# Two heads through one score matmul, and five matmuls for an expert block's second product: a transformer layer with mixture of experts

**Profile.** How to read it: one execution, slowest core, us unless ns; L and a number is a source line. 1 busy time by engine, 2 the same in 40 slices (tenths; PEclk the granted TensorE clock), 3 DMA queues, 4 the chain that set the end, 5 groups by cost and what they waited for, 6 DMA issues and landing times.

```text
span 951.9 us, 21706 instructions
## 1 busy us (share of the span) xinstructions
PE 801.8 (84%) x6599; PEld 738.6 (78%) x6630; DVE 689.5 (72%) x2256; ACT 484.4 (51%) x1220; POOL 519.5 (55%) x510
## 2 busy tenths in 40 slices
PE   3578999999999999999998731999999999999700
PEld 3467788888888888888887621999999999999700
DVE  4646778889898899889977864666666666666434
ACT  4244555555455554545546432666666666666400
POOL 4132334656556555656556464577777777777700
PEclk9778999999999999999999765999999999999955
DMA  3645664568655775566613567788888888878698
GB/s 128 167 120 150 179 181 123 173 194 229 152 182 177 209 196 163 179 179 193 171 53 128 198 237 233 125 133 131 128 129 129 132 133 128 130 130 132 73 360 349
DMA packets 111963, 157.92 MB, mean 166 GB/s; under 512 B 13067, under 2 KB 94955, under 8 KB 111851
## 3 DMA queue, kind: packets, MB, share of 16 engines
q1 hardware_dynamic: 83963, 115.48, 41.0%
q0 software_dynamic: 26736, 36.85, 24.6%
q10 hardware_dynamic: 1152, 4.19, 1.1%
HBM read 74.52 MB, written 81.43 MB: 164 GB/s over the span
## 4 chain that ended last, share of the span: by engine, by line
PE 61%; DVE 13%; DMA 7%; issue 6%; SPq 4%; POOL 4%; ACT 4%; POOLq 0%; DVEq 0%; ACTq 0%
PE bank L551 39%; PE bank L591 4%; PE bank L635 4%; PE bank L769 3%; PE bank L788 3%; PE bank L619 3%; DMA acc<-acc_scr 2%; SPq L532 2%; PE bank L595 2%; DVE stats L1044 2%; DVE rope_b L1075 2%; ACT probs L875 2%; POOL roped L1427 2%; POOL roped L1425 1%; DMA qk_scr<-ropeds_lo 1%
## 5 line engine op out<-in xcount | busy, mean ns | idle before, releaser
L1483 POOL DMA_INDIRECT acc_scr<-yb,token x143 | 222.2, 1554 | 97.6 <-DMA acc_scr<-yb,token 51.5
L1454 POOL DMA_INDIRECT rows_scr<-xn,rows_of x128 | 133.8, 1045 | 56.8 <-issue 30.8
L551 PE MATMUL bank<-wexp,xbT_hi 128*128 x572 | 151.7, 347 | 0.0
L1089 DVE TENSOR_REDUCE row_max<-bank 128x2 f32<-128x512 f32 (+1 forms) x192 | 128.5, 680 | 19.5 <-PE bank L595 18.2
L875 ACT ACTIVATE probs<-bank 128x512 f32<-128x512 f32 x192 | 110.4, 604 | 31.4 <-PE bank L635 31.1
L551 PE MATMUL bank<-wexp,upT_hi 88*128 x572 | 120.1, 302 | 0.1
L591 PE MATMUL bank<-kst,qst 112*128 112x256 f32 (+1 forms) x512 | 99.1, 299 | 20.0 <-DMA kst<-qk_scr 18.7
L1035 DVE TENSOR_TENSOR xbT_lo<-bank,xbT_hi 128x256 fp32r<-128x256 f32 x143 | 60.7, 424 | 64.6 <-ACT xbT_hi L990 64.6
L635 PE MATMUL bank<-qst,kst 114*128 114x256 f32 (+1 forms) x512 | 95.2, 299 | 13.9 <-ACT probs L875 13.0
L1434 POOL TENSOR_SCALAR_AFFINE_SELECT probs<-probs 128x1024 f32<-128x1024 f32 x64 | 69.9, 1092 | 64.8 <-ACT probs L875 63.7
L591 PEld LDWEIGHTS bank<-kst,qst 112*128 112x128 f32 x512 | 76.5, 199 | 27.8 <-DMA kst<-qk_scr 19.7
(11 more groups left out here) (196 smaller groups left out, 2255.4 us busy)
## 6 DMA issues: line engine op xcount, KB each, us to landing
xb<-rows_scr SPq DMA_DIRECT2D x143, 138.0 KB
qk_scr<-ropeds_hi SPq DMA_DIRECT2D x64, 256.0 KB, 2.5
qst<-qk_scr SPq DMA_DIRECT2D x64, 192.0 KB, 4.2
kst<-qk_scr SPq DMA_DIRECT2D x64, 192.0 KB, 4.2
acc<-acc_scr SPq DMA_DIRECT2D x24, 512.0 KB, 14.3
st<-in_wexp SPq DMA_DIRECT2D x16, 608.0 KB, 6.5
qk_scr<-ropeds_lo SPq DMA_DIRECT2D x32, 256.0 KB, 2.9
acc_scr<-zero SPq DMA_DIRECT2D x10, 768.0 KB, 5.7
```

Source lines behind the costliest of these rows:

```text
L551: ins = e.matmul(region, stationary(s, k), moving(m, k), start=(j == 0), stop=(j == n - 1), skip_group_check=True)
L1089: e.tensor_reduce(row_max[:, half, h:h + n, i], view, AX.X, ALU.max).then_inc(s_max)
L1454: e.indirect_dma_start(rows_scr[:, :], bass.IndirectOffsetOnAxis(ap=rows_of[b % 2][:, i, r:r + 1].bitcast(U32), axis=0), x2[:, i, :], None ...
L1483: e.indirect_dma_start(acc_scr[j % NACC][:, :], bass.IndirectOffsetOnAxis(ap=token[j % NW][:].bitcast(U32), axis=0), yb[j % NYB][:], None, ...
```

**Old kernel.**

| | us |
|---|---|
| median of 3 runs | 958.29 (955.14 to 962.01) |
| profiled execution, its time | 953.67 |
| its span (first to last instruction) | 951.9 |
| PE busy | 801.8 |
| DVE busy | 689.5 |
| POOL busy | 519.5 |
| ACT busy | 484.4 |

**Computes.**

```python
x = L0_attn_x                       # (16, 256, 256), float32
x = x + attention(layernorm(x))     # 16 heads of 16, rotary q and k, causal softmax, @ Wo
x = x + ffn(layernorm(x))

def ffn(x):                         # 4096 tokens of width 256
    scores = softmax(x @ Wg.T)      # 16 experts in 4 groups of 4
    topi = top 4 experts inside the token's best 2 groups
    combine = scores at topi, else 0
    h = silu(x @ W1[e].T) * (x @ W3[e].T)                # width 176, each expert e
    y = sum over e of (h @ W2[e].T) * combine[:, e]
    z = silu(x @ Ws1.T) * (x @ Ws3.T) @ Ws2.T            # shared expert, width 352
    return y + z
```

**Modification.**

1. **Scores.** One matmul now serves heads h and h+4: its moving operand is `q[..., h:h+5:4, ...]`, two heads side by side. A unit against key tile 0 is one matmul of 512 columns (two of 256 before), a unit against key tile 1 is two of 256 (four of 128 before). Heads are regrouped for this, with the columns of Wqkv for v and the rows of Wo permuted on the host.
2. **Shared expert.** The width of 352 is padded to 384 and cut into three slices of 128 in place of four of 88. `turn_hid` makes one transpose for f=0 and two for f=1 (two and two before), and `down` 9 matmuls per tile (12 before). `hid` holds both halves side by side, with 32 columns of zeros that POOL clears once. DVE no longer waits, before it writes half 1 of `hid`, for the transpose of half 0.
3. **Experts.** The width of 176 is cut into 112 and 64 in place of 88 and 88. DVE writes the last 64 columns of `up` twice, so that the second transpose puts them in partitions 0 to 63 and 64 to 127. DVE then replaces the second copy by its `lo` part, and the weights of the last 64 rows stand twice in both halves too. One matmul thus makes hi·w and lo·w together, and the second product takes 3 + 2 = 5 matmuls. It costs DVE one more multiply (64 columns) and two subtractions (112x128 and 64x128) in place of one (88x256).

```diff
-NC_E = I // IC
+IA, IB = 112, 64
 SI = 352
-NC_S = SI // IC
+NC_S = -(-SI // P)
+CHUNKS = ((0,), (1, 2))
...
-                    width = S - kt * P
-                    for j in range(heads):
-                        h = 4 * g + first + j
+                    width = 2 * (S - kt * P)
+                    for j in range(heads // 2):
+                        h = 8 * (g // 2) + 2 * (g % 2) + first // 2 + j
                         ins = e.matmul(bank[SCORES[n % 2]][:, j * width:(j + 1) * width],
-                                       k_[0:MAXROW + 2, pair_of(h), kt * P:(kt + 1) * P], q[0:MAXROW + 2, h, kt * P:S],
-                                       start=(j == 0), stop=(j == heads - 1), skip_group_check=True)
+                                       k_[0:MAXROW + 2, pair_of(h), kt * P:(kt + 1) * P],
+                                       q[0:MAXROW + 2, h:h + 5:4, kt * P:S],
+                                       start=(j == 0), stop=(2 * j == heads - 2), skip_group_check=True)
...
-                for c in range(2):
-                    ins = e.transpose(ps[0:IC, c * P:(c + 1) * P], hid[i][:, c * IC:(c + 1) * IC], ident[:])
+                w.wait_ge(s_pad, 2)
+                for n, c in enumerate(CHUNKS[f]):
+                    ins = e.transpose(ps[:, n * P:(n + 1) * P], hid[i][:, c * P:(c + 1) * P], ident[:])
...
-                for c in range(NC_E):
-                    ins = e.transpose(ps[0:IC, c * P:(c + 1) * P], up[j % 2][:, c * IC:(c + 1) * IC], ident[:])
-                ins.then_inc(s_up_turned)
+                e.transpose(ps[:, 0:P], up[j % 2][:, 0:P], ident[:])
+                e.transpose(ps[:, P:2 * P], up[j % 2][:, IA:IA + 2 * IB], ident[:]).then_inc(s_up_turned)
...
-                product(ps[:, 0:D], lambda s, k: upT[j % 2][s][:, k, :],
-                        lambda m, k: weights(j, m, KT * SI + k * D, D, IC), NC_E).then_inc(s_y)
+                hi, lo = upT[j % 2], upT_lo[j % 2]
+                first = [weights(j, m, KT * SI, D, IA) for m in range(2)]
+                rest = [weights(j, m, KT * SI + D, D, P) for m in range(2)]
+                parts = ((hi[0:IA, 0, :], first[0]), (hi[0:IA, 0, :], first[1]), (lo[:], first[0]),
+                         (hi[:, 1, :], rest[0]), (hi[:, 1, :], rest[1]))
+                for n, (left, right) in enumerate(parts):
+                    ins = e.matmul(ps[:, 0:D], left, right, start=n == 0, stop=n == len(parts) - 1,
+                                   skip_group_check=True)
+                ins.then_inc(s_y)
...
-                w.wait_ge(s_hid_turned[i], 2 * b + f)
-                e.scalar_tensor_tensor(out=hid[i][:], in0=gate_u[i][:], scalar=0.5, in1=ps[:, I:2 * I], op0=ALU.mult,
-                                       op1=ALU.mult).then_inc(s_hid[i])
+                w.wait_ge(s_hid_turned[i], 2 * b)
+                e.scalar_tensor_tensor(out=hid[i][:, f * I:(f + 1) * I], in0=gate_u[i][:], scalar=0.5,
+                                       in1=ps[:, I:2 * I], op0=ALU.mult, op1=ALU.mult).then_inc(s_hid[i])
...
-                e.tensor_tensor(up[j % 2][:], silu[:], bank[(2, 3)[j % 2]][:, I:SI], ALU.mult).then_inc(s_up)
+                ps = bank[(2, 3)[j % 2]]
+                e.tensor_tensor(up[j % 2][:, 0:I], silu[:], ps[:, I:SI], ALU.mult)
+                e.tensor_tensor(up[j % 2][:, I:I + IB], silu[:, IA:I], ps[:, I + IA:SI], ALU.mult).then_inc(s_up)
...
-                lo_of([u[:] for u in upT[j % 2]],
-                      bank[(4, 5)[j % 2]][0:IC, 0:NC_E * P].rearrange("p (c t) -> p c t", c=NC_E)).then_inc(s_upT)
+                ps, hi = bank[(4, 5)[j % 2]], upT[j % 2]
+                lo_of((hi[0:IA, 0, :], upT_lo[j % 2][:]), ps[0:IA, 0:P])
+                lo_of((hi[IB:P, 1, :], hi[IB:P, 1, :]), ps[IB:P, P:2 * P]).then_inc(s_upT)
```

More of the change, by code:

```diff
@@ L41 @@
 NACC = 3
-WE = KT * SI + NC_E * D
+WE = KT * SI + 2 * D
 NEG = -1e30
@@ L227, in layer_kernel @@
         wsg = pair("wsg", [P, KT, 2 * SI + E])
-        ws2 = pair("ws2", [IC, NC_S, D])
+        ws2 = pair("ws2", [P, NC_S, D])
         x1 = [sb1(f"x1_{i}", [P, TPB, D], F32) for i in range(2)]
         x2T = [pair(f"x2T{i}", [P, KT, S]) for i in range(2)]
-        gate_t, gate_u, hid = ([sb1(f"{x}{f}", [P, I], F32) for f in range(2)] for x in ("gate_t", "gate_u", "hid"))
+        gate_t, gate_u = ([sb1(f"{x}{f}", [P, I], F32) for f in range(2)] for x in ("gate_t", "gate_u"))
+        hid = [sb1(f"hid{f}", [P, NC_S * P], F32) for f in range(2)]
         stage_part = ExitStack()
@@ L235, in layer_kernel @@
         stage_part.close()
-        hidT = [pair(f"hidT{i}", [IC, NC_S, P]) for i in range(TPB)]
+        hidT = [pair(f"hidT{i}", [P, NC_S, P]) for i in range(TPB)]
         xn2 = [sb1(f"xn2_{i}", [P, TPB, ROW], F32) for i in range(NXN)]
@@ L270, in layer_kernel @@
         silu = sb2("silu", [P, I], F32)
-        up = [sb2(f"up{i}", [P, I], F32) for i in range(2)]
-        upT = [pair(f"upT{i}", [IC, NC_E, P], part2) for i in range(2)]
+        up = [sb2(f"up{i}", [P, I + IB], F32) for i in range(2)]
+        upT = [sb2(f"upT{i}", [P, 2, P], F32R) for i in range(2)]
+        upT_lo = [sb2(f"upT_lo{i}", [IA, P], F32R) for i in range(2)]
         yb = [sb2(f"yb{i}", [P, D], F32) for i in range(NYB)]
@@ L295, in layer_kernel @@
         s_stack = sems("s_stack", 2)
-        s_const, s_identb = sem("s_const"), sem("s_identb")
+        s_const, s_identb, s_pad = sem("s_const"), sem("s_identb"), sem("s_pad")
         s_stats, s_aggr, s_veps, s_rstd, s_shift, s_norm = (
@@ L367, in weight_views @@
                     a[name].rearrange("(k p) n -> p k n", p=rows))
-        WEIGHTS = (("wqkv", wqkv, P), ("wo", wo, P), ("wsg", wsg, P), ("ws2", ws2, IC))
+        WEIGHTS = (("wqkv", wqkv, P), ("wo", wo, P), ("wsg", wsg, P), ("ws2", ws2, P))
         def maxima_unit(j):
@@ L913, in hid_hi @@
                 w.wait_ge(s_w, 4)
-                e.activation(hidT[i][0][:, 2 * f:2 * f + 2, :],
-                             ps[0:IC, 0:2 * P].rearrange("p (c t) -> p c t", c=2), ACT.Copy).then_inc(s_hidT_hi[i])
+                e.activation(hidT[i][0][:, CHUNKS[f][0]:CHUNKS[f][-1] + 1, :],
+                             ps[:, 0:len(CHUNKS[f]) * P].rearrange("p (c t) -> p c t", t=P), ACT.Copy
+                             ).then_inc(s_hidT_hi[i])
             def shared(b, k):
@@ L1000, in hidden_hi @@
                 w.wait_ge(s_y, j - 1)
-                e.activation(upT[j % 2][0][:],
-                             bank[(4, 5)[j % 2]][0:IC, 0:NC_E * P].rearrange("p (c t) -> p c t", c=NC_E), ACT.Copy
-                             ).then_inc(s_upT_hi)
+                e.activation(upT[j % 2][:], bank[(4, 5)[j % 2]][:, 0:2 * P].rearrange("p (c t) -> p c t", c=2),
+                             ACT.Copy).then_inc(s_upT_hi)
             def result(j):
@@ L1468, in gpsimd_program @@
                 elif stage == "setup" and k == 1:
+                    for v in hid:
+                        e.memset(v[:, SI:NC_S * P], 0.0).then_inc(s_pad)
                     for v in vhat:
@@ L1520 @@
     cols = np.arange(D).reshape(H, PAIRS, 2).transpose(2, 1, 0).reshape(-1)
-    order = np.concatenate([cols, D + cols, np.arange(2 * D, 3 * D)])
+    by_pair = np.arange(D).reshape(2, 2, 4, HD).transpose(0, 2, 1, 3).reshape(-1)
+    order = np.concatenate([cols, D + cols, 2 * D + by_pair])
     s1, s3 = np.asarray(L0_ffn_Ws1).T, np.asarray(L0_ffn_Ws3).T
@@ L1529 @@
                             .reshape(E, P, KT * SI))
-    wexp[:, :IC, KT * SI:] = w2.reshape(E, NC_E, IC, D).transpose(0, 2, 1, 3).reshape(E, IC, NC_E * D)
+    wexp[:, :IA, KT * SI:KT * SI + D] = w2[:, :IA]
+    wexp[:, :IB, KT * SI + D:] = wexp[:, IB:, KT * SI + D:] = w2[:, IA:]
     arrays = {
@@ L1533 @@
         "wqkv": np.ascontiguousarray(w[:, order]),
-        "wo": np.ascontiguousarray(L0_attn_Wo),
+        "wo": np.ascontiguousarray(np.asarray(L0_attn_Wo)[by_pair]),
         "wsg": np.ascontiguousarray(np.concatenate([s1[:, :I], s3[:, :I], np.asarray(L0_ffn_Wg).T, s1[:, I:], s3[:, I:]],
                                                    axis=1)),
-        "ws2": np.ascontiguousarray(np.asarray(L0_ffn_Ws2).T),
+        "ws2": np.concatenate([np.asarray(L0_ffn_Ws2).T, np.zeros((NC_S * P - SI, D), np.float32)]),
         "wexp": wexp,
```

5 lines of the change are left out of this document (3 added, 2 removed).

**Outcome.** Run time went down by 3.0%.

The changed kernel takes **928.43 us** (median of 4 runs, 925.15 to 932.97) against 956.71 us for the kernel before, run beside it on the same chip (median of 4, 955.03 to 962.01): a ratio of 0.970, 95% interval [0.964, 0.976]. The forecast was 923 us. The profiled execution took 925.15 us, 923.3 of it the span; the one of before had a span of 951.9, so the span became 28.6 us shorter where the sum said 35.1.

A forecast was written before the change was run, and what follows sets the result against it. PE alone was taken to bound the experts' loop, and a fixed circle of PE and DVE the batches. Savings of 19.5 us (batches) and 15.6 (experts), together 35.1, took 958.3 to 923 us, range 915 to 930.

The forecast's parts named there:

- The experts' term: Experts' loop: one matmul fewer per step, 2.12 to 2.01 us, over 143 blocks 15.6 us saved.
- the adds hold it: Rival, experts' loop: DMA adds slow down, the step stays at 2.12 us, only batches gain, 939 us; chance 0.05.
- DVE adds to the step: Rival, experts' loop: DVE's extra work lengthens the step to 2.49 us, slower than before at 992 us; chance 0.02.
- The first half of the period: Batches, up to `base`: 0.69 us per batch to be had before DVE's own work ends last.
- The second half: Batches, after `base`: two score units and one transpose fewer on PE's chain save 0.55 us per batch.
- DVE idle enough: Batches, after `base`: PE leads and DVE has 2.9 us of idle time, so PE's 0.55 us saving counts.
- batches that still take 30 us: Sign of being wrong: the batch period stays at 30 us in place of the forecast 29.2.
- DVE holds the batches: Rival, batches: DVE's row of work limits the gain to 0.5 us per period, not 1.24; 933 us, chance 0.13.
- The start-up: First 116 us, where PE is far from full: a gain of 0.5 us was taken.
- The last batches: From the eleven periods' end to the first expert block: 5.4 us, of which 2.9 from five `down` on the chain.
- The rule for an isolated matmul: Scores: gap of N/2.4 plus 2.5 ns, so merging saves nothing; as a rival 930 us, chance 0.06.
- a load grows with its columns: Experts' widened transposes: load of P/1.2 ns, 73 ns for 88 and 107 for 128, would take back 9.6 us.

The follow-up runs named there:

- experts_only: Kernel before with only the experts' 112 and 64 split and five matmuls, heads regrouped with one matmul each: 0.981 of the kernel before.
- after_again: The changed kernel, no edit, measured and profiled again beside the kernel before: 0.970 of the kernel before.
- scores_only: Kernel before with only the paired-head score matmuls and the reordering of V and Wo: 0.988 of the kernel before.
- shared_only: Kernel before with only the shared expert's three slices of 128, heads regrouped with one matmul each: 0.993 of the kernel before.
- batches_only: Kernel before with the paired scores and the shared expert's three slices, experts as before: 0.983 of the kernel before.
- pairs_kt1: Changed kernel with key tile 0 back to two matmuls of 256 columns, key tile 1 still paired: 0.971 of the kernel before.
- before_again: The kernel before, no edit, measured and profiled again on the same chip as the changed kernel: 1.001 of the kernel before.

**Why the prediction was right, and where it was not.**

**The experts' term was right.** Forecast 15.6 us, measured 17.5. The step lost 0.124 us, not 0.109; five matmuls, equal transposes, DVE at 87% (88 forecast), `xbT_lo` without idle time, POOL at 0.46 us, `upT_lo`'s slack at 0.86 (0.78 forecast) all came out. The 0.01 us allowed for the wider transposes was not needed: by the loop's own figures the whole price of one matmul, 0.12, was saved. `experts_only` confirms it with 18.3 us [15.3, 21.3]. Both rivals for this stage (the adds hold it, DVE adds to the step) fell.

**The first half of the period was right.** Forecast 0.69 us, measured 0.62; DVE's stretch without a pause was named as what would end last next, and it does: `base` starts without a wait, 17.17 of 17.41 us are DVE's.

**The second half was right where nothing came late, and lost for a reason that no row had shown.** The forecast was "2 x 0.21 + 0.11 + 0.02 = 0.55 us, with DVE idle enough", and with it 1.24 us per batch. In the first period of after the second half fell by 0.48 us (12.40 to 11.92), and the whole period by 1.1 (30.43 to 29.34). In nine of the eleven it gave -0.2 to -0.4 in place of +0.55, and the mean of the periods fell by 0.47 only, to 29.94: the forecast's own sign of being wrong there, "batches that still take 30 us", came true. PE's pieces shrank as priced there too; but ACT and DVE started 2 to 3 us after the matmuls that they needed had ended, and PE then waited 0.3 to 0.4 us for the bank of a `row_max` that had begun late. The first profile of before, from which the sum was made, has no such wait, so nothing in its rows could give the term. The assumption that "DVE idle enough" stands for is borne out: in the first period DVE works 9.81 of 11.91 us there, and PE waits for none of the banks that it reads. For the steady periods the rival "DVE holds the batches" gave 0.5 us against 0.47 measured, but that is chance: DVE's work bounds the first half, as the sum had it, and not the second.

**The start-up was under-sized.** "In the first 116 us PE is far from full, I take 0.5" gave 4.0 us. PE's busy time there fell by 3.8 us (78.88 to 75.09), the stretch by 4.0. PE is far from full there on average, yet what it does stands in the row that the rest waits for, at a mean grant of 0.86. `after_again` repeats it (116.2 to 111.8). `scores_only` had 113.0 and `shared_only` 115.6 there, so most of it goes with the scores; which waits there got shorter was not read.

**The last batches** gave 2.2 us of 5.4. The three periods up to the last `x` took 1.3 us longer than before (78.0 against 76.7), where two were to give 2.5. The `down` products behind it were priced rightly: nine in 1.93 us at the half clock, as 2.57 less 0.64 said, and in the stretch from the last `x` to the end of the last one 3.1 us were gained against 2.9. One row of the chain there:

```profile
542.01 1.93 PE bank L555 x9
```

**The sum** came out within 6 us because the start-up and the experts gave 5.4 us more than forecast where the periods and the last batches gave 11.6 less. The forecast's own range, 915 to 930, held in part by luck: a start-up that was under-sized made up for what the late signals took. In `batches_only` the same edits gave 16.0 us [13.1, 18.9] on another chip, nearer to the forecast's 19.5 than the 11.4 and 13.4 of the two pairs of profiles. There `experts_only` shows that the batches of before have the late waits too, so that both sides lose by them.

**The skill's two rules.** The rule for an isolated matmul in the section "Back-to-back issue gap" (the Trainium skill, "TensorE: Matmul & The Clock Gate") would have made the merging worth nothing; `scores_only` gave 1.2%, and by `pairs_kt1` no measurable part of it came from anywhere but the matmuls of 128 columns, so the trace does not agree. By the Trainium skill, the same page, section "LDWEIGHTS (loading the stationary operand)", a load grows with its columns, and the widened transposes would have cost more; they take 0.11 us each as before, and the step shows no loss.

**What to carry to other kernels.**

Read a steady stretch period by period, and in a second profile, before one period or a mean of them stands for the rule: here the first period showed the forecast's 29.3 us and nine others 30.1. When the trace says that an engine waited for another, hold the start against the end of the instruction that it needed. Where 2 us lie between them, the cause is not the other engine's work, and not that of the engine that is held up next. Price a merged or widened matmul from rows of its own kind: four of 128 columns into two of 256 pays, two of 256 into one of 512 does not. And a stage in which an engine is seldom busy can still have that engine on its path, as the start-up here did.

**What was not expected of the hardware.**

Completion signals of PE: for some 8 us in each batch the trace shows them late or not at all. In after, the mask matmul that ended at 313.96 us signalled at 317.00, and a scores matmul that ended at 315.07 signalled at 317.72; ACT's `probs` waited 1.28 us, until 317.75. In one profile of before there were 2 of them, in the other 309, in those of the other kernels 232 to 314. It is not only the records: the engines that wait do start later, and the second half of a period gets 0.1 to 1.6 us longer with it, in the batches of before (`experts_only`) as in those of the change. Where nothing stands waiting at that time, as in `before_again`, it costs nothing. Its cause is open.

A float32 matmul's time here hardly follows its columns below 256: 0.112 us at 128, 0.118 at 256, and 0.23 at 512.
